# Softmax attention in a seven-stage transformer kernel: two engines' 14 inner groups written out, and the next tokens' halves moved behind the projection's

### Which function is being tuned?

```python
x = x + 0.5 * moe(layernorm(x))            # "M0"
x = x + decay_attention(layernorm(x))      # "A0"
x = x + 0.5 * moe(layernorm(x))            # "M1" (and "C1", which combines and prepares weights)
x = x + 0.5 * fp4_ffn(layernorm(x))        # "F0"
x = x + bias_attention(layernorm(x))       # "A1", the stage of the change
x = x + 0.5 * fp4_ffn(layernorm(x))        # "F1"

def bias_attention(h):                     # h: 32 x 256 x 128
    q, k, v = heads(h @ w_q), heads(h @ w_k), heads(h @ w_v)     # 16 heads of 64
    scores = einsum('bhqd,bhkd->bhqk', q, k) + position_bias
    attn = softmax(scores, axis=-1)
    ctx = merge(einsum('bhqk,bhkd->bhqd', attn, v))
    return ctx @ w_o
```

### What does the change do?

VectorE and ScalarE run groups 1 to 14 from code that is written out, in place of a loop; TensorE, GpSimd and SyncE keep their loops. In unit 17, ScalarE takes the high half of the projection before that of the next tokens, and VectorE makes `biased_max` and the projection's low half before the low half of the next tokens. For ScalarE the two are in different banks in that unit: the projection is in `v_ps`, the next tokens are in `act_ps`.

```diff
@@ VectorE, body(i, first, ahead), for each unit k
-                    if k == Z_UNIT + 1 and ahead:
-                        keep_low_z(i + 1)
                     if k + 3 < GROUP_UNITS or ahead:
                         biased_max(*unit_behind(i, k, 3))
                     if has_slot(g, j // 2, ahead):
                         (keep_low_second if j % 2 else keep_low_first)(*projection(i, g, j // 2))
+                    if k == Z_UNIT + 1 and ahead:
+                        keep_low_z(i + 1)
                     if k > 0 and split_by(k - 1) == BY_VECTOR:
                         low_part(i, k - 1)
@@ VectorE
-            loop_groups(v, 1, GROUPS - 1, lambda i: body(i, False, True))
+            for i in range(1, GROUPS - 1):
+                body(i, False, True)
@@ ScalarE, body(i, first, ahead), for each unit k
+                    if has_slot(g, j // 2, ahead):
+                        (take_high_second if j % 2 else take_high_first)(*projection(i, g, j // 2))
                     if k == Z_UNIT + 1 and ahead:
                         take_high_z(z_use(i))
-                    if has_slot(g, j // 2, ahead):
-                        (take_high_second if j % 2 else take_high_first)(*projection(i, g, j // 2))
                     if k + 2 < GROUP_UNITS or ahead:
                         exponent(*unit_behind(i, k, 2))
@@ ScalarE
-            loop_groups(act, 1, GROUPS - 1, lambda i: body(i, False, True))
+            for i in range(1, GROUPS - 1):
+                body(i, False, True)
```

### What does the profiler show before the change?

One profiled execution on the slowest core, in us unless ns is written; L12 is line 12 of the kernel. 1 busy time (PEld: TensorE's weight loads), 2 busy tenths in 40 slices (PEclk: granted clock), 3 DMA queues, 4 the chain that ended last, 5 costly groups with the idle time before them and its releaser, 6 DMA issues. The chain is left out here.

```text
span 2716.7 us, 65517 instructions
## 1 busy us (share of the span) xinstructions
PE 2008.3 (74%) x15627; PEld 1459.7 (54%) x15627; DVE 2188.3 (81%) x8123; ACT 1713.1 (63%) x4680; POOL 1787.0 (66%) x2408
## 2 busy tenths in 40 slices
PE   2329996584318998038868989898999898995887
PEld 2319886363318887016654555555555555553565
DVE  5427998686426999579989999999999999996897
ACT  3216553453215554246549999999999999994564
POOL 5765777003774777335637888888888888884555
PEclk9999998796559999569989999999999999997899
DMA  5134443402133443520005755555555555563000
GB/s 180 53 84 124 128 130 98 134 0 109 52 81 114 129 127 112 173 66 0 0 1 110 139 130 128 135 135 133 135 133 131 132 135 132 133 135 74 16 20 27
DMA packets 703426, 272.51 MB, mean 100 GB/s; under 512 B 560020, under 2 KB 688852, under 8 KB 702468
## 3 DMA queue, kind: packets, MB, share of 16 engines
q1 hardware_dynamic: 680628, 229.75, 34.6%
q0 software_dynamic: 17408, 35.82, 4.2%
q10 hardware_dynamic: 5200, 4.84, 0.6%
HBM read 59.31 MB, written 44.24 MB: 38 GB/s over the span
## 5 line engine op out<-in xcount | busy, mean ns | idle before, releaser
L2182 ACT ACTIVATE p_prob<-p_neg,p_neg_max 128x256 f32<-128x256 f32 x1024 | 509.0, 503 | 8.8 <-DVE p_neg_max L2075 8.7
L1032 POOL DMA_INDIRECT results_by_token<-p_e_result,p_e_slot x288 | 283.6, 985 | 156.8 <-DVE p_e_result L975 80.3
L2075 DVE CUSTOM_DVE_ANT_0 p_neg<-p_s_ps,top_bias 128x256 f32<-128x256 f32 x1024 | 380.8, 407 | 0.0
L2275 POOL TENSOR_TENSOR p_parts<-p_prob,p_parts 128x512 f16<-128x512 f32 x320 | 368.9, 1162 | 0.0
L2268 POOL TENSOR_SCALAR p_prob<-p_prob,p_inverse 128x256 f32<-128x256 f32 x640 | 328.7, 527 | 40.2 <-DVE p_inverse L2081 40.1
L2308 PE MATMUL p_o_ps<-p_probT,p_val 128*128 128x256 f16 x1024 | 282.9, 276 | 77.2 <-DMA p_probT<-p_parts 76.8
L718 POOL DMA_INDIRECT rows_by_expert<-p_r_z,p_r_target x256 | 247.5, 967 | 125.1 <-issue 104.8
L869 PE MATMUL p_e_o_ps<-p_w,p_e_hT 128*128 x2304 | 281.5, 275 | 0.4 <-issue 0.4
L2309 PE MATMUL p_o_ps<-p_probT,p_val 128*128 128x256 f16 x1024 | 279.4, 273 | 0.0
L2310 PE MATMUL p_o_ps<-p_probT,p_val 128*128 128x256 f16 x1024 | 279.4, 273 | 0.0
L869 PEld LDWEIGHTS p_e_o_ps<-p_w,p_e_hT 128*128 128x128 f32 x2304 | 268.4, 192 | 4.0 <-issue 2.1
(11 more groups left out here) (280 smaller groups left out, 5607.1 us busy)
## 6 DMA issues: line engine op xcount, KB each, us to landing
p_e_z<-rows_by_expert SPq DMA_DIRECT2D x144, 129.0 KB
p_e_affine<-p_affine SPq DMA_DIRECT2D x144, 128.0 KB, 2.0
p_got<-results_by_token SPq DMA_DIRECT2D x64, 256.0 KB, 2.9
p_e_b<-p_b SPq DMA_DIRECT2D x144, 64.0 KB
p_probT<-p_parts SPq DMA_TRANSPOSE x512, 2.8
results_by_token<-p_e_result,p_e_slot POOLq DMA_INDIRECT x288
p_r_w<-in_w SPq DMA_DIRECT2D x2, 2048.0 KB, 7.8
p_w<-in_w SPq DMA_DIRECT2D x2, 2048.0 KB, 12.0
```

The lines of the kernel that those rows point to most:

```text
L1032: pool.indirect_dma_start(dram_results, bass.IndirectOffsetOnAxis(ap=slot[q][:, t:t + 1], axis=0), result[q % 2][:, t, :], None).then_inc( ...
L2075: ins = v.tensor_tensor_reduce(neg[k % NEGS][:, t, :], s_ps[k % SCORES][:, t, :], bias[:, t, h, :], -1.0 / SCORE_SCALE, HUGE, ALU.add, ALU ...
L2182: ins = act.activation(prob[k % PROBS][:, t, :], neg[k % NEGS][:, t, :], ACT.Exp, bias=neg_max[k % NEGS][:, t:t + 1], scale=-1.0, accum_ou ...
L2275: pool.tensor_tensor(parts[k % PROBS][:, LOW, :, :], prob[k % PROBS][:], parts[k % PROBS][:, HIGH, :, :], ALU.subtract)\
```

### What were the times without the change?

| | before |
|---|---|
| time, median of 3 runs | 2718.13 us (2717.69 to 2720.15) |
| the profiled execution's own time | 2718.58 us |
| its span | 2716.7 us, 65517 instructions |
| VectorE busy over the span | 2188.3 us (81%) |
| ScalarE busy over the span | 1713.1 us (63%) |
| TensorE busy, matmul | 2008.3 us (74%) |
| GpSimd busy | 1787.0 us (66%) |
| instruction fetch, queues q8 and q14 | 190 packets, 2.11 MB |

### What was predicted before the run?

VectorE and ScalarE, each busy about 186 of 200 us, were taken to pace each other. From 2718.1 us, 20 for the loop's edge and 3 for the reordering came off: 2695 us, range 2681 to 2712.

### Did it help?

Change in run time: -1.0%.

| | before | after |
|---|---|---|
| median, us | 2718.68 (4 runs, 2717.69 to 2720.15) | 2692.22 (4 runs, 2691.69 to 2693.92) |
| ratio, 95% interval | | 0.9900 (0.9885 to 0.9915) |
| span of the profiled execution, us | 2716.7 | 2690.0 |
| instructions in it | 65517 | 62825 |
| instruction queue q14, packets | 123 | 108 |

The kernel is 26.5 us faster. The first view is the list of waits of the kernel after for the stretch of the earlier trace rows (us in total, times, longest). Lines have moved by one or two: ScalarE's halves are now L2194 (`act_ps`) and L2199 (`v_ps`), VectorE's still L2104 and L2093.

What follows compares the result with a forecast made beforehand.

Steps and rivals of the forecast that it cites:

- the two mechanisms that were to gain: Writing out the groups removes ScalarE's gap, 20 us; reordering unit 17 removes VectorE's wait for the next tokens' half, 3 us.
- the loop's edge: ScalarE's idle gap before a new group's first projection half, on the pacing path: 1.41 us, 14 of them worth 20 us.
- the written-out code runs without stalls: Read from group 0, already written out: ScalarE finished 147 instructions in 50 us against the loop's 143, 2.8% more.
- The feared way to the slow side: Fetching longer code stalls VectorE and ScalarE, 1.4 us twice a group: 2776 us, half as many 2737; slower: chance 0.07.
- the first half: Unit 17: VectorE's 1.31 us wait goes, about 0.6 us replaces it; VectorE 0.8 us ahead, `act_ps` free 0.5 us later.
- that chain hands most of the 0.8 us back: Later `act_ps` delays TensorE, then ScalarE's `v_ps` two units on; of VectorE's 0.8 us lead only 0.2 us a group stays.

### Why was the prediction right?

The kernel went from 2718.7 to 2692.2 us, ratio 0.9900 (0.9885 to 0.9915); 2695 was forecast. The direction, the two mechanisms that were to gain and the total were right. That the total came within 3 us is in part luck: the loop's edge was counted some 2 to 4 us too high and the reordering some 6 to 10 us too low, and the two partly cancel.

**Main cause: a refetch of ScalarE's loop, 1.35 us a group.** Before the change ScalarE stood 1.41 us once a group with nothing to wait for, and VectorE waited behind it. Writing out ScalarE alone took 16.0 us off, writing out VectorE alone nothing (ratio 1.0006), both 17.8. The prediction had 14 gaps of 1.41 us, 20 us; a loop of 14 rounds returns to its head 13 times, and by the medians each return gave 1.35, 17.6 us (the first gave 0.64, so that the traces' intervals sum to 16.5). The prediction called the gap "the loop's edge", and that is only half right: with the loop kept and 64 instructions put ahead of it, the gap was gone as well (17.0 us off), and the instruction queue carried 59 packets in place of 123. Code is fetched here in packets of 8 KB, one for about 128 instructions. ScalarE's loop of 338 touched four such blocks and was fetched again at each return, in five packets; shifted, it touches three and is not. VectorE's loop of 351 touched three and had no gap; with 200 instructions put ahead of it, it touched four and got a gap of over 2 us. The Trainium skill, Runtime: NRT & Kernel Launch, Instruction fetch mechanics, says that an engine holds two blocks of 256 instructions and fetches again after a taken branch out of them. The packets and both shifted loops agree on the refetch after the branch; the block that the traces show is 128 instructions, not 256. The price here is 1.35 us a return on ScalarE and 1.57 on VectorE.

**That the written-out code runs without stalls** was read from group 0 of the kernel before (the last 8 of those 50 us were already the loop's first round), and held: ScalarE has no wait for nothing left. The feared way to the slow side, that longer code has to be fetched and both engines stall for it, did not come: the written-out kernel fetches less (108 packets for 123), since the loop before was fetched again each round, and VectorE's written-out code, 26 packets more, cost nothing measurable (ratio 1.0006).

**The reordering was mis-sized: 3 us forecast, 9 to 13 measured.** The step read the first half well. VectorE waits 0.55 us for the projection's half in place of 1.31 for the next tokens', and gives the reciprocal in unit 17 0.77 us sooner (3.37 us after that of unit 16, from 4.14). TensorE gets its bank 0.5 us later and stands 1.27 us for it, and ScalarE's and VectorE's next halves in `v_ps` are late by it: VectorE's new wait in unit 19 is 0.73 us. All that was foreseen. The step that failed is the next, "that chain hands most of the 0.8 us back". It handed back 0.07 us. In unit 19 VectorE's low part, two instructions that take 0.87 us together undisturbed, already took 1.94 us, as it made no headway while GpSimd subtracted, and GpSimd's start hangs on the reciprocal of unit 17, which had moved by the full 0.77. The new wait lies inside that older one: the pair shrank to 1.09 us and still ended 0.97 us after GpSimd's subtractions, where it had ended 0.90 after them. Only the reciprocal's instant counted, 0.77 - 0.07 = 0.70 us a group, which is the period's fall from 64.08 to 63.38 us, 10.5 us over the 15 groups that have next tokens.

Four kernels bear this out. 0.60 us of VectorE's work added before that reciprocal cost 0.60 us a group, and the same work added after it cost nothing. An order that gives VectorE nearly the same lead (0.69 us) and TensorE its bank 0.5 us sooner was no faster (period 63.40). Changing ScalarE's order alone cost the 0.42 us by which it delays VectorE. The Trainium skill, SBUF — State Buffer, Who interferes with whom, says that a VectorE instruction with two inputs in SBUF contends with a GpSimd instruction that reads SBUF, and that the ports they share are locked exclusively. The trace agrees, as the pair ended 0.90 us after GpSimd's subtractions whether it started 1.04 or 0.44 us before their end.

**What the profile had shown already.** The page of before named VectorE's low part (L2086) with a mean of 711 ns for one instruction; an undisturbed one lasts 0.48 us, and two of them, which overlap, 0.87. That difference was a wait in the dress of busy time, 1.07 us a group of it in unit 19, and no list of waits has it. The prediction summed waits alone.

**The two parts add up.** 1.35 and 0.70 make the 2.05 us of the changed kernel's period. The measured totals of the parts, 17.8 and 12.6 us, are 4 us over the whole's 26.5, within their intervals; in the traces' own intervals they are 16.4 and 9.5 us against 26.9.

### What carries over to other kernels?

A loop on one engine is worth writing out, or only moving by some instructions, where its code straddles too many blocks of the fetch: here a loop in three blocks of 128 instructions stayed and one in four was fetched again each round. The sign is a wait for nothing once a round, and an instruction queue that carries more packets than the code is long. Before a new wait is charged, look at what follows it on that engine: an instruction that takes longer than its like is waiting too, and swallows what comes before it. A change that lets TensorE stand longer can be free in its wait and still cost the clock, so such orders are compared by the spread of the period and not only by its median.

### What did the runs show of the hardware that was not expected?

- A loop that is not fetched again is as fast as the written-out groups: 2692.1 against 2692.2 us.
- A loop of 338 instructions in four blocks of 128 cost five packets and 1.35 us at each return; in three blocks it cost none.
- The place of a loop in an engine's code, which no line of the kernel states, decided 17.0 us.
- 200 semaphore increments on VectorE lengthened the kernel by 17.3 us, 86 ns each.
- TensorE stood 1.85 us in each of 15 groups; in three of them its clock fell to 1.2 GHz for some 3.4 us. In the kernels where it stood 1.27 us for that bank it did not fall in these groups. What sets the three apart was not found.
